# Cross-attention and RWKV block on eight cores: k made by chunk ahead of q, heads as row tiles, scores interleaved with value tiles

## The diff under test

- h and the k weights of one chunk of 128 channels become one tensor and one transfer; these four come first, then the vectors, the value weights and the q weights in two halves. Nothing is loaded for the latents by themselves: they are the last columns of h. VectorE rounds the k weights, ScalarE h; GpSimd makes the rest of the value weights.
- TensorE makes k first, by chunk (the three passes of a chunk ordered by which part is ready), then q by output tile.
- q is no longer padded. The score passes of a head take 32 partitions (a row tile) of q and k; the four heads of a group follow each other within each of the three passes, each into a PSUM bank of its own.
- Score groups alternate with value tiles, and value tiles with transposes. Probabilities, their transposes and the inverse sums have a buffer for each of the four groups.

```diff
         att_at = top[0]
+        q_w = place(KT, KT, P)
+        out_w = place(KT, C, at=att_at)
+        x_tok, xb_att, xb_mlp = (place(C) for _ in range(3))
+        top[0] = -(-top[0] // 8) * 8
+        l1_at = top[0]
+        probs_at = top[0]
+        hk = place(KT, HK)
         k_w = pair("k_w", KT, C)
-        out_w = place(KT, C, at=att_at)
-        x_tok, xb_att, xb_mlp = (place(C, at=att_at + (KT + i) * C) for i in range(3))
-        l1_at = top[0]
+        probs = [place(GH, NKEY, at=probs_at + g * GH * NKEY) for g in range(NG)]
+        assert probs_at + NG * GH * NKEY <= top[0]
+        pT_size = KT * GH * T
+        v_w_at = top[0]
+        v_w_in = place(KT, C)
+        v_w2_at = top[0]
         v_w = pair("v_w", KT, C)
-        q_w = place(KT, C)
-        h = place(KT, NKEY)
+        pT = [place(KT, GH * T, at=v_w_at), place(KT, GH * T),
+              place(KT, GH * T, at=v_w2_at), place(KT, GH * T, at=v_w2_at + pT_size)]
+        assert v_w2_at + 2 * pT_size <= v_w2_at + 2 * KT * C
         h2 = pair("h", KT, KW)
         kT = pair("kT", KT, KW)
         V = place(4, C)
-        q_pad = pair("q_pad", NH, T)
+        q2 = pair("q", KT, T)
         S = place(4, NKEY)
         warm = S[:, 0, 0:P]
-        probs_at = top[0]
-        probs = [place(GH, NKEY) for _ in range(2)]
-        pT_at = top[0]
-        pT = [place(4, GH * T) for _ in range(2)]
-        k_w_in, q_full = place(KT, C, at=probs_at), place(NH, T, at=probs_at + KT * C)
-        v_w_in = place(KT, C, at=pT_at)
-        mask_in, v_bias = place(NCTX, at=pT_at + KT * C), place(C, at=pT_at + KT * C + NCTX)
-        mask_add = place(NKEY)
-        rinv_wide = [place(P) for _ in range(2)]
-        rinv_T = [place(T) for _ in range(2)]
+        mask_in, v_bias, mask_add = place(NCTX), place(C), place(NKEY)
+        rinv_wide = [place(P) for _ in range(NG)]
+        rinv_T = [place(T) for _ in range(NG)]
         neg_max, row_sum = place(NH), place(NH)
-        latents = place(KT, T)
+        h_raw, k_w_raw = hk[:, :, 0:KW], hk[:, :, HK - C:HK]
+        latents = hk[:, :, NCTX:NKEY]
...
-        Q_BANKS, V_BANKS = 4, (7, 1, 2, 3)
-        OUT_BANKS, UP_BANKS, DOWN_BANK = 4, 0, 4
+        K_BANKS, Q_BANKS, SCORE_BANKS, V_BANKS = 0, 4, 0, (4, 5, 4, 5)
+        PV_BANKS, KT_BANKS = (4, 5, 4, 5), (6, 7, 6, 7)
+        OUT_BANKS, UP_BANKS, DOWN_BANK = 0, 0, 4
         HC = C // 2
         PIECES = [slice(0, SPLIT), slice(SPLIT, C)]
-        RINV = [PS[:, 2 + g % 2, P:P + T] if g < NG - 1 else PS[:, 6, 0:T] for g in range(NG)]
+        RINV = [PS[:, PV_BANKS[g], P:P + T] if g < NG - 1 else PS[:, 3, 0:T] for g in range(NG)]
...
-            sp.dma_start(flat(latents), d["latents"]).then_inc(lat_in, 16)
-            def load_q_w(k):
-                sp.dma_start(q_w[:, k, :], d["q_w"][:, k * C:(k + 1) * C]).then_inc(q_in[k], 16)
-            def load_chunk(k):
-                sp.dma_start(h[:, k, :], d["h"][:, k * NKEY:(k + 1) * NKEY]).then_inc(h_in[k], 16)
-                sp.dma_start(k_w_in[:, k, :], d["k_w"][:, k * C:(k + 1) * C]).then_inc(kw_in[k], 16)
-            load_q_w(0)
-            load_q_w(1)
-            load_chunk(0)
-            load_q_w(2)
-            load_q_w(3)
-            load_chunk(1)
+            for k in range(KT):
+                sp.dma_start(hk[:, k, :], d["hk"][:, k * HK:(k + 1) * HK]).then_inc(hk_in[k], 16)
             sp.dma_start(consts[:, 0:EARLY], d["consts"][:, 0:EARLY]).then_inc(c_in, 16)
-            load_chunk(2)
-            load_chunk(3)
             sp.dma_start(flat(v_w_in), d["v_w"]).then_inc(v_in, 16)
-            sp.dma_start(consts[:, EARLY:NCONST], d["consts"][:, EARLY:NCONST]).then_inc(rest_in, 16)
+            for half in range(2):
+                cols = slice(half * 2 * C, (half + 1) * 2 * C)
+                sp.dma_start(q_w[:, 2 * half:2 * half + 2, :, :].rearrange("p m k c -> p (m k c)"),
+                             d["q_w"][:, cols]).then_inc(q_in[half], 16)
             sp.dma_start(mask_in[0:T, :].bitcast(I32), d["mask"].to_broadcast([T, NCTX])).then_inc(m_in, 16)
             sp.dma_start(v_bias, d["v_b"].to_broadcast([P, C])).then_inc(vb_in, 16)
+            sp.dma_start(consts[:, EARLY:NCONST], d["consts"][:, EARLY:NCONST]).then_inc(rest_in, 16)
             sp.dma_start(flat(up_w), d["up_w"]).then_inc(up_in, 16)
-            sp.wait_ge(k_full, KT)
+            sp.wait_ge(q_full_s, KT)
...
-            keep_warm(8, 7, warm)
-            pe.wait_ge(lat_in, 16)
+            keep_warm(14, 7, warm)
+            def keys(k, part_w, part_h):
+                for m in range(KT):
+                    mm = pe.matmul(PS[:, K_BANKS + m, 0:KW], k_w[part_w][:, k, m * P:(m + 1) * P], h2[part_h][:, k, :],
+                                   start=(k == 0 and part_w == 0 and part_h == 0), stop=(k == KT - 1 and part_w == 1))
+                    if k == KT - 1 and part_w == 1:
+                        mm.then_inc(k_full, 1)
             for k in range(KT):
-                pe.wait_ge(q_in[k], 16)
-                for m in range(KT):
-                    mm = pe.matmul(PS[:, Q_BANKS + m, 0:T], q_w[:, k, m * P:(m + 1) * P], latents[:, k, :],
+                pe.wait_ge(kw_hi, k + 1)
+                pe.wait_ge(h_hi, k + 1)
+                keys(k, 0, 0)
+                pe.wait_ge(h_lo, k + 1)
+                keys(k, 0, 1)
+                pe.wait_ge(kw_lo, k + 1)
+                keys(k, 1, 0)
+            for m in range(KT):
+                if m % 2 == 0:
+                    pe.wait_ge(q_in[m // 2], 16)
+                for k in range(KT):
+                    mm = pe.matmul(PS[:, Q_BANKS + m, 0:T], q_w[:, m, k, :], latents[:, k, :],
                                    start=(k == 0), stop=(k == KT - 1))
-            mm.then_inc(q_full_s, 1)
-            keep_warm(2, 0, warm)
-            pe.wait_ge(start_set, 3)
-            for k in range(KT):
-                pe.wait_ge(h_lo, k + 1)
-                pe.wait_ge(kw_lo, k + 1)
-                for m in range(KT):
-                    mm = split_product(PS[:, m, 0:KW], [w[:, k, m * P:(m + 1) * P] for w in k_w],
-                                       [x[:, k, :] for x in h2], k == 0, k == KT - 1)
-                    if k == KT - 1:
-                        mm.then_inc(k_full, 1)
+                mm.then_inc(q_full_s, 1)
             def values(kt):
                 if kt == 0:
                     pe.wait_ge(vw_lo, KT)
-                    pe.wait_ge(q_raw, KT)
-                else:
-                    pe.wait_ge(k_out, kt + 1)
+                    pe.wait_ge(q_split, 2)
+                if kt >= 2:
+                    pe.wait_ge(v_out, kt - 1)
                 for k in range(KT):
                     mm = split_product(PS[0:KSZ[kt], V_BANKS[kt], :], [x[:, k, KOFF[kt]:KOFF[kt] + KSZ[kt]] for x in h2],
                                        [w[:, k, :] for w in v_w], k == 0, k == KT - 1)
                 mm.then_inc(v_full, 1)
-            def scores(g, heads):
-                for j in heads:
-                    hd = g * GH + j
-                    if j == 0:
-                        pe.wait_ge(k_out, g + 1)
-                        pe.wait_ge(q_split, g + 1)
-                    if hd == GH - 1:
-                        pe.wait_ge(v_out, 1)
-                    if hd >= GH:
-                        pe.wait_ge(s_out, hd - GH + 1)
-                    split_product(PS[0:T, score_bank(hd), 0:KW], [q[:, hd, :] for q in q_pad],
-                                  [x[:, g, :] for x in kT], True, True).then_inc(s_full, 1)
+            def scores(g):
+                pe.wait_ge(q_split, g + 1)
+                if g == 0:
+                    pe.wait_ge(k_out, KT)
+                for n, (part_q, part_k) in enumerate(((1, 0), (0, 1), (0, 0))):
+                    for j in range(GH):
+                        if n == 0 and g:
+                            pe.wait_ge(s_out, (g - 1) * GH + j + 1)
+                        rows = slice(j * DH, (j + 1) * DH)
+                        mm = pe.matmul(PS[0:T, SCORE_BANKS + j, 0:KW], q2[part_q][rows, g, :], kT[part_k][rows, g, :],
+                                       start=(n == 0), stop=(n == 2))
+                        if n == 2:
+                            mm.then_inc(s_full, 1)
...
+            scores(0)
             values(0)
-            scores(0, range(GH))
-            for kt in range(1, 4):
-                values(kt)
-            scores(1, (0, 1))
-            for g in range(NG):
-                turn(g, (0, 1))
-                if g + 1 < NG:
-                    scores(g + 1, (2, 3))
-                else:
-                    out_step(1)
-                turn(g, (2, 3))
-                if g == NG - 1:
-                    turn_rinv(g)
-                if g + 2 < NG:
-                    scores(g + 2, (0, 1))
-                else:
-                    out_step(2 * (g + 2 - NG))
-                pv(g)
-            out_step(KT - 1)
+            scores(1)
+            values(1)
+            turn(0, (0, 1))
```

(234 more changed lines are left out.)

17 lines of the change are left out of this document (7 added, 10 removed).

## What the kernel has to compute

```python
def layer0(ctx, x, mask, ...):            # ctx 361x512, x 100x512 per core; NH = 16 heads of DH = 32
    h = concatenate([ctx, x])             # 461 keys
    q = (x @ q_w + q_b).reshape(100, NH, DH)
    kmat, v = split(h @ kv_w + kv_b)      # 461 x NH x DH each
    attn = softmax(where(mask, einsum('khd,nhd->hkn', q, kmat) / DH, -inf))
    a = einsum('hkn,nhd->khd', attn, v).reshape(100, 512) @ out_w + out_b + x
    out = gelu(rmsnorm(a, postnorm_w) @ mlp_w1 + b1) @ mlp_w2 + b2 + x
# layer 1 takes out: LayerNorm, token shift, low-rank mixing, decay, a recurrence over
# 100 steps (16x16 state per head, 32 heads), group norm, gate, Wo, a squared-ReLU feed-forward
```

## Baseline

| | |
|---|---|
| time, median of 3 runs | 166.88 us (166.59 to 184.12) |
| the profiled execution's own time | 166.06 us |
| its span, slowest core (core 7) | 164.3 us (cores 159.4 to 164.3) |
| PE busy | 150.7 us, 92% |
| DVE busy | 101.5 us, 62% |
| ACT busy | 79.1 us, 48% |
| chain that ended last, share of PE | 68% |
| 33.0 to 42.8 us: PE busy, mean clock, DMA share | 9.80 us, 1.00, 0.95 |
| 46.4 to 66.0 us: PE, DVE, ACT busy | 19.13, 12.86, 12.22 us |

### Its profile

The page is one execution under the profiler, slowest core; times in us unless marked ns, Lnnn a source line. Parts: engine busy times, 40 slices in busy tenths (PEclk is TensorE's granted clock), DMA queues, the critical chain, the costliest instruction groups (busy, mean ns, idle before and its releaser), DMA issues.

```text
span 164.3 us, 2774 instructions; the slowest of 8 cores (159.4 to 164.3 us)
## 1 busy us (share of the span) xinstructions
PE 150.7 (92%) x1055; PEld 124.3 (76%) x1055; DVE 101.5 (62%) x244; ACT 79.1 (48%) x197; POOL 31.7 (19%) x55
## 2 busy tenths in 40 slices
PE   7199975999999998999999979999989999999992
PEld 7099863777878676888988669999947744888981
DVE  0033469963578852767666656645899997436813
ACT  3024229360178565798877677417210390207710
POOL 1000000000005500000000100391199778300000
PEclk9959999599999999999999999999999999999999
DMA  5999999998999610699999991000000000000001
GB/s 84 220 241 211 200 345 258 308 341 293 286 309 347 263 54 0 190 309 308 311 327 305 327 409 62 0 4 2 0 0 4 0 0 0 2 4 0 0 0 50
DMA packets 5281, 26.18 MB, mean 159 GB/s; under 512 B 700, under 2 KB 1768, under 8 KB 3604
## 3 DMA queue, kind: packets, MB, share of 16 engines
q1 hardware_dynamic: 5268, 26.01, 51.9%
HBM read 25.80 MB, written 0.20 MB: 158 GB/s over the span
## 4 chain that ended last, share of the span: by engine, by line
PE 68%; DMA 8%; SPq 6%; DVE 6%; ACT 5%; POOL 4%; issue 2%; DVEq 0%; ACTq 0%
PE PS L578 9%; PE PS L521 9%; DMA arena<-in_v_w 8%; PE PS L362 8%; PE PS L364 7%; PE PS L363 7%; PE PS L432 4%; POOL arena L1258 3%; PE PS L629 3%; PE PS L718 2%; PE PS L638 2%; PE PS L615 2%; PE PS L561 2%; PE PS L469 2%; PE PS L454 2%; SPq L322 2%
## 5 line engine op out<-in xcount | busy, mean ns | idle before, releaser
L778 ACT ACTIVATE arena<-arena 100x461 f32<-100x461 f32 x16 | 10.8, 675 | 15.0 <-DVE arena L986 14.8
L521 PEld LDWEIGHTS PS<-arena 128*128 128x128 f32 x128 | 16.3, 191 | 1.7 <-issue 0.4
L1258 POOL TENSOR_TENSOR arena<-arena 128x400 f32<-128x400 f32 x15 | 15.3, 1036 | 10.1 <-ACT arena L909 7.3
L521 PE MATMUL PS<-arena 128*128 128x100 f32 x128 | 16.2, 273 | 0.2 <-DVE arena L1042 0.2
L578 PE MATMUL PS<-arena 128*128 128x100 f32 x128 | 15.9, 275 | 0.3 <-POOL arena L1245 0.3
L578 PEld LDWEIGHTS PS<-arena 128*128 128x128 f32 x128 | 15.5, 192 | 0.7 <-issue 0.6
L1137 DVE TENSOR_TENSOR_SCAN arena<-PS,arena 128x400 f32<-128x400 f32 x16 | 15.6, 979 | 0.0
L369 PE MATMUL PS<-arena 128*128 128x128 f32 x96 | 14.5, 303 | 1.0 <-POOL h_lo L1210 1.0
L369 PEld LDWEIGHTS PS<-arena 128*128 128x128 f32 x96 | 13.6, 215 | 2.0 <-POOL h_lo L1210 1.0
L1218 POOL TENSOR_TENSOR arena<-arena 100x512 f32<-100x512 f32 x2 | 2.5, 1286 | 50.0 <-DMA arena<-in_mlp_b 50.0
L1055 DVE TENSOR_TENSOR down_w_lo<-arena,down_w_hi 128x512 fp32r<-128x512 f32 x16 | 11.0, 687 | 0.4 <-ACT down_w_hi L834 0.3
(11 more groups left out here) (186 smaller groups left out, 342.5 us busy)
## 6 DMA issues: line engine op xcount, KB each, us to landing
arena<-in_up_w SPq DMA_DIRECT2D x1, 4096.0 KB, 25.2
arena<-in_down_w SPq DMA_DIRECT2D x1, 4096.0 KB, 32.0
arena<-in_mix_w SPq DMA_DIRECT2D x1, 1280.0 KB, 8.7
arena<-in_q_w SPq DMA_DIRECT2D x4, 256.0 KB, 7.5
arena<-in_k_w SPq DMA_DIRECT2D x4, 256.0 KB, 8.4
arena<-in_v_w SPq DMA_DIRECT2D x1, 1024.0 KB, 12.5
arena<-in_out_w SPq DMA_DIRECT2D x1, 1024.0 KB, 20.7
arena<-in_Wv SPq DMA_DIRECT2D x1, 1024.0 KB, 11.8
```

The lines of the kernel that those rows point to most:

```text
L521: mm = pe.matmul(PS[:, UP_BANKS + j % 4, 0:T], up_w[:, k, j * P:(j + 1) * P], normed[:, k, :], start=(k == 0), stop=(k == KT - 1))
L778: act.activation(probs[g % 2][0:T, j, :], S[0:T, hd % 4, :], ACT.Exp, scale=-1.0, bias=neg_max[0:T, hd:hd + 1], accum_out=row_sum[0:T, hd: ...
L1258: pool.tensor_tensor(Z[:, t, :, :], Z[:, t, :, :], r32, ALU.mult).then_inc(p_pool, 1)
```

## Forecast, written ahead of the run

TensorE was taken as the limit up to the output projection. 166.9 less 7.6 (scores) less 3.3 (earlier start) gave 156.0 us; half a microsecond added gave 156.5, 152 to 162 in 8 of 10 cases.

## Measured

Change in run time: -2.8%.

The changed kernel takes 0.972 of the time of the kernel before, 95% interval 0.966 to 0.978. Its two undisturbed executions took 161.3 and 162.4 us; by the ratio that is 4.7 us less than the 166.8 us before, where 10.4 us less was forecast.

A forecast was written before the change was run, and what follows sets the result against it.

The forecast's parts named there:

- half a microsecond: Added to the sum of 156.0 us for a later down-weight landing or a lower clock after the wait for q weights.
- Row tiles run together: Attention scores: four heads on four row strips overlap, so passes cost 2.5 us instead of 10.1; 7.6 us go.
- An earlier start: Start of the attention: last q weights at 22 to 23.5 us, first scores at about 24.3 us, 3.3 us earlier.
- The length of the attention: Attention stage: interleaving scores, values and transposes should hold it to about 31 us, ending near 55 us.
- The 28 us: Attention stage: what is left of TensorE's busy 38 us, above the about 23 us estimated for VectorE.
- The MLP keeps its loads: Behind the attention: the MLP and everything after it keep their order and loads; no term beyond half a microsecond.
- The strongest way to a slower end: Attention: strips run one after another, q weights land at 30 us, TensorE restarts slower; about 171 us, slower given 0.03.
- The 0.49 us a pass: In the slower case, TensorE, idle before, restarts at 0.49 instead of 0.21 us a pass for some 5 us.

## Looking back

### Why the prediction was wrong

It said 156.5 us (152 to 162) and that the MLP and everything behind it would keep their order and their loads, with half a microsecond set aside for a later landing of the down weights and for the clock. The kernel took 0.972 (0.966 to 0.978) of the time before, about 162.2 us. The direction was right, the size was not, and the failed step is that half microsecond: the wait for the down weights and the lower clock behind it cost the slowest core 9.6 us against a core without them (160.6 against 151.0).

- **Row tiles run together: right.** The prediction took the score passes of four heads on four row strips to overlap and to cost about 2.5 us in place of 10.1. Twelve of these passes took 0.81 us on core 2, four groups 3.2 us. With all heads put on one strip the twelve took 2.67 us. The Trainium skill, "TensorE: Matmul & The Clock Gate", Part 3 (Packing small matmuls), gives a speedup of 3.07 for four row tiles of 32 with 512 columns; 2.67 / 0.81 = 3.3 with 462 columns here, near it and a little above.
- **An earlier start: right, too small.** Forecast 24.3 us, with the last q weights at 22 to 23.5 us; measured 22.6, since TensorE could start on q at 17.65 us and had no further wait in it. No run tries the new order of the loads alone.
- **The length of the attention: right, in part by luck.** Forecast 31 us, measured 30.0 (22.6 to 52.6), against 38.35 before. The score passes account for 6.9 of these 8.3 us (10.1 less 3.2). The prediction had no term for the rest, which is about what the clock had cost the slowest core before: from 27.5 to 33.0 us it averaged 0.69 on core 7, which makes 1.7 us as an estimate (0.31 of 5.5), where the changed kernel had 1.00. The 28 us that the prediction names for TensorE in this stage leave out the 2.5 us of its own score passes. TensorE does set the pace: with the wait for the down weights gone, the single strip cost 7.3 us on cores with the same clock.
- **The MLP keeps its loads: wrong.** This is the main cause of the measured outcome. The down weights, one transfer of 4 MB with one semaphore, landed at 61.0 us before and VectorE turned to them at 67.9 us: a margin of 6.9 us on the slowest core, less than the gain that was forecast, and only 1.5 us on core 5. After the change they were wanted at 55 to 56 us. They landed between 52.6 and 56.8 us on four cores, two of which waited 0.5 and 1.7 us, and at 62.1 to 62.4 us on four others. These waited 5.7 to 6.6 us, TensorE sat idle, and the granted clock then stood at the lower level, 1.2 GHz, for several microseconds: eight up passes took 1.66 us against 0.87. Core 2 ended at 160.6 us where core 4 ended at 151.0. With the down product fed from weights that had landed long before, the twelve undisturbed cores ended at 150.0 to 151.9 us, and with the down weights in four transfers at 150.1 to 154.6. The landing before could have been computed from the issue time and the 32.0 us of the page of DMA issues; the prediction summed the bytes up to the q weights but not those up to the down weights.
- **Two errors of opposite sign.** Without the wait the kernel would take about 153.7 us, an estimate (151.9 us, the slowest undisturbed core without the wait, and the 1.8 us by which a time exceeds its slowest core). The prediction's sum without its half microsecond is 156.0. So its gains were some 2.3 us too small, and the wait, about 8.5 us in the time (162.2 less 153.7), was 8 us more than it allowed.
- **Why half the cores.** The cause that the runs show is the mask and the biases, which are read from one row of memory for all partitions. With a row of memory for every partition, the same packets and bytes, the down weights landed by 54.1 us on all eight cores, and the undisturbed ones ended at 149.4 to 151.9 us. How these reads delay a core is shown in part. Core 2 moved 125 GB/s from 16 to 22 us where its partner, core 3, moved 302, and each of its 16 DMA engines spent 7.2 us on packets of 2048 bytes against 4.7. Over all pairs the longer packets make 1.5 to 4.3 us, and the down weights landed 5.6 to 9.5 us later. Layer 1's loads, asked for at 50 to 53 us, can take part of the bandwidth on top. With them held back until the down weights were in, the latest landing was 59.9 us in place of 62.4, one execution against one and with every core of the former at 0.82 of the clock, so the size is not shown; undisturbed cores still ended at up to 159.3 us. Why it is one core of a pair, and which, no run settles.
- **The strongest way to a slower end**, strips that run one after another with q weights at 30 us, did not occur. With one strip for all heads undisturbed cores ended at 159.0 to 164.2 us. The 0.49 us a pass that this rival took for the lower clock is misread: it is the first value pass behind a wait, and the next ones follow at 0.23 us; from 29.4 us on, with the clock down, they took 0.43.

So the change ends the attention 13.3 us earlier from the slowest core before (core 7, 65.9) to the slowest after (core 2, 52.6), and 8.0 to 13.3 us earlier core by core. Undisturbed cores that had their weights in time keep all of it: core 4 takes 98.3 us from there (52.7 to 151.0), as long as core 7 took before (65.9 to 164.3, 98.4 us). On the slowest core 9.6 us are given back (160.6 against 151.0).

### What to carry to other kernels

When a change brings a stage forward, work out for every load behind it the landing time (issue plus landing) and when it is first wanted; once a margin is used up, what the stage gains beyond it is lost in a wait, and the core with the latest landing sets the time. A large tensor that is used piece by piece should come in pieces with a semaphore each: here that took the latest undisturbed core from 162.3 to 154.6 us. A row that is read into all partitions by a repeating source is small in bytes and can still be costly ahead of large loads; storing it once per partition brought every undisturbed core to 151.9 us or less.

### What the runs showed of the hardware

- Packets with one source row had no steady price. The mask's 100 packets took 0.4 to 2.2 us of each of the 16 engines from core to core in one execution, and 0.4 to 0.6 us when each read its own address. The Trainium skill, "DMA: Bandwidth & Descriptors", Rules for kernel authors, allows a source to repeat (a broadcast); the mask and the biases are loaded so here, and for the mask it cost up to 1.8 us.
- A wait of 6.2 us of TensorE cost 9.6 us. The first down step came 7.1 us later, at 64.8 us (core 2) where it came at 57.7 us without the wait (core 4). The first two down steps with the up tiles behind them took 6.1 us (64.78 to 70.89) in place of 3.6 (57.7 to 61.3), at the lower clock. Behind the first down step core 4 took 93.3 us to its end, and core 2 took 95.8.
- With four heads on one strip of 32 partitions, TensorE's clock averaged 0.68 over 14 us in which it was never idle, on some cores and not on others. In the profile of the changed kernel, with the heads on four strips, all eight cores had 1.00 from 25 to 53 us. The strip alone does not decide it: with the heads on four strips and the down weights in four transfers one core averaged 0.75 from 23 to 35 us, and was never idle either. What decides it was not tried.
